# One sort tile in 32 leaves GpSimd's scatter: its 128 rows are stored one by one from ScalarE's and SyncE's queues

## The chip, the core and the metric

The kernel runs on one core of one Trainium2 chip. The metric is device time of one execution in microseconds (us); lower is better. The engines in this text: PE (TensorE), DVE (VectorE), ACT (ScalarE), POOL (GpSimd) and SP (SyncE, which here only loads registers and issues transfers). A "q" behind an engine's name in a row (SPq) means its sequencer, the part that reads instructions and issues transfers.

## The reference, cut to what matters

A graph layer with attention over edges: 12,500 nodes with 64 features, 412,500 edges with 18 attributes. Per edge a key, a value and a query part are computed, then a softmax over the edges of each source node, a weighted sum per node, a residual and a layer norm.

```python
qkv = x @ qkv_w + qkv_b                      # q, k: 4 heads x 8, v: 4 heads x 16
qe = q[s] * scale + (edge_attr @ q_rpe_w + q_rpe_b)
ke = k[t] + (edge_attr @ k_rpe_w + k_rpe_b)
ve = v[t] + (edge_attr @ v_rpe_w + v_rpe_b)
compat = einsum('ehd,ehd->eh', qe, ke)
m = segment_max(compat, s); ex = exp(compat - m[s]); den = segment_sum(ex, s)
out = segment_sum(ve * (ex / (den[s] + 1e-16)), s)
x = layernorm(x + out)
```

## The kernel before, in words

The program has three stages. `tables_stage` makes the table of keys and values per node (`kv_dram`), the ids of all edges and the place at which each node's edges begin. `sort_stage` goes over all edges and writes one record of 104 floats (416 bytes: four partial logits, key, value) per edge to `rec_dram`, at a row computed on the chip, so that the edges of a node lie together. `attend_stage` reads the records by node and does the softmax, the sums and the layer norm.

The change is in `sort_stage`. A **tile** is 128 edges, one per partition. A **unit** is four tiles (512 edges); there are 808 units, 3,223 tiles of them real. Two units are a **pair**, which is loaded together; there are 404 pairs. Every engine runs its own list of units in order (`steps`, or `pair_steps` for SP): 16 units written out, then a loop whose body holds 8 units (4 pairs), then 8 units written out. Engines meet through semaphores (`wait_ge`, `then_inc`); nothing else sets the order.

What one unit `u` costs each engine:

- SP, once per pair (`load_loop`): it waits until PE has finished the features (`feats`) of the pair that used the buffers four pairs earlier, then issues three transfers: `edge_in` (attributes), `ids_b` (ids, 768 KB) and `w_in` (64 rows of `kv_dram`, at a row number that `value_load` brings from SBUF into a register: a TENSOR_LOAD).
- PE (`tensor_loop`): three groups of matmuls, `ps_cnt` (counts), `ps_look` (where each edge's node stands) and `ps_feat` (features).
- ACT (`scalar_loop`): one pair of activations on 1,024 columns per unit (`lo_offsets` and `lo_turned` on even units, `dst_offsets` and `dst_turned` on odd ones), a copy `free_rec`, and `records`, the copy of `ps_feat` into `recs[j]`, j = u mod 8. `records` waits until the scatter of the unit that used `recs[j]` before, u - 8, has landed (`scattered[j]`).
- DVE (`vector_loop`): one-hot tables, `ranks`, `picks`, `place` (which makes `place_i`, the row number of each edge, and waits for `records`) and `total` (the logits in `recs`).
- POOL (`send_loop`): four indirect transfers per unit (L680), each scattering one tile's 128 records from `recs[j]` to the rows in `place_i[j]`. POOL sends unit u - 4 in its step u.

After the last scatter POOL waits for all of them and starts gathering records for `attend_stage`.

Of the kernel before, what the change touches and what calls it, by code (L numbers as in the profile page):

```python
# [11 lines left out]
I32 = mybir.dt.int32  # L12
ALU = mybir.AluOpType
# [3 lines left out]
P = 128  # L17
# [60 lines left out]
NPS = NU // PU  # L78
assert SMAX + SX + P <= CE and WP * WG == NCH and NCH % NU == 0 and WG % PU == 0 and NB % (2 * XG) == 0 and NT % 32 == 0
# [410 lines left out]
def sort_stage(nc, T, x, attr, dst_tiles, id_dram, kv_dram, rec_dram, qx_dram):  # L490
# [9 lines left out]
    with ExitStack() as ctx:  # L500
# [44 lines left out]
        qk = [sb(f"qk{i}", [P, CT, DH]) for i in range(NS)]  # L545

# [28 lines left out]
        true_sums, true_rows, true_based = sem("true_sums"), sem("true_rows"), sem("true_based")  # L575
        LOADS = {False: 16 * 3, True: 16 * 2}
# [3 lines left out]
        sent = [sum(u * CT + m < REAL_TILES for u in range(c, NCH, NU) for m in range(CT)) for c in range(NU)]  # L580
# [4 lines left out]

        def steps(eng, step, head=True):

            for u in range(HEAD if head else 0):
                step(u, u % NU, u // NU)
            with eng.Fori(HEAD // NU, NCH // NU - 1) as it:  # L590
                for j in range(NU):
                    step(NU * it + j, j, it)
            for u in range(NCH - NU, NCH):
                step(u, u % NU, u // NU)

        def pair_steps(eng, step):

            for q in range(HEAD // PU):
                step(q, q % NPS, q // NPS)
            with eng.Fori(HEAD // NU, NCH // NU - 1) as it:  # L600
                for j in range(NPS):
                    step(NPS * it + j, j, it)
            for q in range(NP - NPS, NP):
                step(q, q % NPS, q // NPS)

# [27 lines left out]
        def load_loop(sp, general):  # L633
            z = UNITS[general]
            if general:
                sp.dma_start(dst_i[:, :], dst_tiles).then_inc(dst_in, 16)

            def step(q, j, turn):
# [9 lines left out]
                if not general:  # L648
                    w = sp.value_load(win_row[0:1, at_q], min_val=0, max_val=NN - WIN)
                    sp.dma_start(w_in[j][0:WIN, 0:KV], kv_dram[bass.ds(w, WIN), :]).then_inc(loaded[j], 16)  # L650
                    if starts(q, 2 * NPS) and q >= NPS:
                        for k in parts_at(q - NPS):
                            x_part_in(sp, k)
                    if isinstance(q, int) and q >= NP - NPS:
# [3 lines left out]
                        for k in parts_at(q - (NP - NPS)):  # L658
                            rows_part_out(sp, k)

            pair_steps(sp, step)

        def send_loop(pool, general):
# [9 lines left out]
            def send(u, j):  # L673
# [9 lines left out]
            def step(u, j, turn):  # L683
# [1008 lines left out]
```

## Time and profile before

| what | us |
|---|---|
| median of 3 runs | 4795.01 (4794.69 to 4797.51) |
| profiled execution, first to last instruction (its span) | 4790.5 |
| busy within the span: PE / DVE / POOL / ACT | 3946.2 / 3942.4 / 3551.7 / 2673.6 |
| first scatter of the sort issued, last one issued | 120.1, 4204.2 |

The span is that of one profiled execution; the page gives no other time for it. The runs' times lie 4.2 to 7.0 us above that span, the median 4.5 us. The sort takes about 85% of it. No engine is busy throughout, so the shares do not say which one sets the pace: that is read from who waits for whom.

### The profile page before, as it was taken

The numbers are of one execution on the slowest core, as the hardware profiler recorded it, in microseconds if no ns is written. First come the engines' busy times: TensorE is split into PE (matmuls) and PEld (weight loads), VectorE is DVE, ScalarE is ACT, GpSimd is POOL, SyncE is SP. The second block draws the span as 40 slices with busy tenths as digits, with TensorE's granted clock in tenths as the row PEclk, the third lists the DMA queues.
The fourth block names the chain that finished last, engine by engine and source line by source line (L and its number), as shares of the span: only waits on it lengthen the run. The fifth ranks groups of instructions, "written<-read, shape, count | busy, mean of one in ns | idle before, by whom it ended". The sixth has DMA issues, their size and how long they took to land. (4 is left out here: it accounts for less than half of the span.)

```text
span 4790.5 us, 81050 instructions
## 1 busy us (share of the span) xinstructions
PE 3946.2 (82%) x18881; PEld 3597.3 (75%) x18881; DVE 3942.4 (82%) x17278; ACT 2673.6 (56%) x5384; POOL 3551.7 (74%) x3666
## 2 busy tenths in 40 slices
PE   7898888888888888888888888888888888669997
PEld 6887777777777777777777777777777777657775
DVE  7898888888888888888888888888888888769998
ACT  3665555555555555555555555555555555425566
POOL 1677777777777777777777777777777777767887
PEclk6555555555555555555555555555555555579999
DMA  7543333333333333333333333333333333689996
GB/s 194 161 138 131 131 131 131 128 127 130 131 131 131 129 126 130 131 131 131 131 126 128 131 131 131 131 129 127 130 131 131 131 131 128 131 321 385 371 360 256
DMA packets 319201, 759.44 MB, mean 159 GB/s; under 512 B 139232, under 2 KB 197487, under 8 KB 305995
## 3 DMA queue, kind: packets, MB, share of 16 engines
q1 hardware_dynamic: 195605, 385.17, 24.0%
q0 software_dynamic: 123520, 373.41, 21.8%
q8 instruction: 28, 0.46, 0.0%
q14 instruction: 48, 0.39, 0.0%
HBM read 570.54 MB, written 187.75 MB: 158 GB/s over the span
## 5 line engine op out<-in xcount | busy, mean ns | idle before, releaser
L680 POOL DMA_INDIRECT rec_dram<-recs,place_i x3223 | 3091.2, 959 | 1005.3 <-issue 982.8
L844 PE MATMUL ps_feat<-w_in,edge_in 83*128 83x128 f32 x6464 | 1662.2, 439 | 677.5 <-ACT recs L857 676.8
L844 PEld LDWEIGHTS ps_feat<-w_in,edge_in 83*128 83x128 f32 x6464 | 1441.5, 328 | 850.6 <-issue 491.7
L826 PE MATMUL ps_look<-free_rec,lo_hotT 128*128 128x98 f32 x6464 | 1610.1, 431 | 2.5 <-ACT lo_hotT L879 2.5
L719 DVE SCALAR_TENSOR_TENSOR matches<-ids_b,digit,ps_const 128x128 bf16<-128x128 int16 (+3 forms) x3232 | 1570.0, 541 | 0.0
L826 PEld LDWEIGHTS ps_look<-free_rec,lo_hotT 128*128 128x128 f32 x6464 | 1473.8, 333 | 2.8 <-ACT lo_hotT L879 2.8
L857 ACT ACTIVATE recs<-ps_feat 128x512 f32<-128x512 f32 x808 | 481.7, 596 | 1686.0 <-DMA rec_dram<-recs,place_i 1680.0
L740 DVE SCALAR_TENSOR_TENSOR place_i<-first,rank 128x4 int32<-128x4 f32 x808 | 131.4, 163 | 739.7 <-ACT recs L857 739.5
L729 DVE CUSTOM_DVE_ANT_0 picked<-hi_hot,ps_look 128x98 f32<-128x98 bf16 x3232 | 630.2, 251 | 3.3 <-PE ps_look L826 3.3
L704 DVE TENSOR_TENSOR lo_hot<-digit,ps_const 128x1024 bf16<-128x1024 f32 x404 | 490.3, 1214 | 0.0
L879 ACT ACTIVATE lo_hotT<-lo_hotT,one 128x1024 f32<-128x1024 f32 x404 | 463.0, 1146 | 0.1
L874 ACT ACTIVATE lo_hotT<-ids_b,minus_p 128x1024 f32<-128x1024 int16 x404 | 460.7, 1140 | 4.2 <-DMA w_in<-kv_dram 4.2
L890 ACT ACTIVATE edge_in<-edge_in,one 64x1024 f32<-64x1024 f32 x404 | 463.0, 1146 | 0.0
L884 ACT ACTIVATE edge_in<-ids_b,minus_p 64x1024 f32<-64x1024 int16 x404 | 459.0, 1136 | 0.0
L816 PE MATMUL ps_cnt<-hi_hot,lo_hot 128*128 128x98 bf16 x3232 | 431.4, 285 | 25.9 <-DVE hi_hot L706 25.7
L1390 PE MATMUL ps_sum<-msg_all,ident 128*128 128x256 f32 (+2 forms) x1890 | 430.2, 384 | 18.9 <-issue 9.0
L1390 PEld LDWEIGHTS ps_sum<-msg_all,ident 128*128 128x128 f32 x1890 | 359.5, 194 | 111.8 <-DVE msg_all L1651 44.9
L816 PEld LDWEIGHTS ps_cnt<-hi_hot,lo_hot 128*128 128x128 bf16 x3232 | 375.0, 148 | 79.6 <-DVE hi_hot L706 27.7
L706 DVE TENSOR_TENSOR hi_hot<-digit,ps_const 128x784 bf16<-128x784 f32 x404 | 389.4, 964 | 0.0
L729 DVE DVE_READ_ACCUMULATOR2_ANT first<- 128x1 f32 x3232 | 266.3, 82 | 0.0
L719 DVE DVE_READ_ACCUMULATOR matches<-ids_b,digit,ps_const 128x1 f32 x3232 | 265.9, 82 | 0.0
L1568 ACT ACTIVATE ps_prob<-ps_lg,neg 128x36 f32<-128x36 f32 (+25 forms) x392 | 102.7, 262 | 250.6 <-DVE neg L1483 250.6
(191 smaller groups left out, 2563.5 us busy)
## 6 DMA issues: line engine op xcount, KB each, us to landing
ids_b<-id_dram SPq DMA_DIRECT2D x404, 768.0 KB
rec_dram<-recs,place_i POOLq DMA_INDIRECT x3223, 2.2
edge_in<-in_attr SPq DMA_DIRECT2D x404, 72.0 KB
w_in<-kv_dram SPq DMA_DIRECT2D x404, 24.0 KB
qx_dram<-qx SPq DMA_DIRECT2D x7, 679.0 KB, 13.1
kv_dram<-kvt SPq DMA_DIRECT2D x14, 336.0 KB, 3.6
xt<-in_xT SPq DMA_DIRECT2D x14, 224.0 KB, 3.7
qx<-in_x SPq DMA_DIRECT2D x7, 448.0 KB
```

Source lines behind the costliest of these rows:

```text
L680: pool.indirect_dma_start(rec_dram[:, :], bass.IndirectOffsetOnAxis(place_i[j][:, m:m + 1], 0), recs[j][:, m, 0:ROW], None).then_inc(scatt ...
L704: dve.tensor_tensor(lo_hot[j][:, :, :], digit[j][:, 0, :].unsqueeze(2).broadcast_to((P, PT, P)), ps_const[:, 0:1, :].broadcast_to((P, PT, ...
L719: last = dve.scalar_tensor_tensor(matches[j % NS][:, junk:junk + before], ids_b[jp][:, 1, first_edge:first_edge + before], digit[jp][:, 2, ...
L729: ins = dve.tensor_tensor_reduce(out=picked[j % NS][:, m, :], in0=hi_hot[j // PU][:, j % PU * CT + m, :], in1=ps_look[j % NS][:, m, 0:NB], ...
L816: last = nc.tensor.matmul(ps_cnt[:, 0:NB], lo_hot[jp][:, j % PU * CT + m, :], hi_hot[jp][:, j % PU * CT + m, :], start=False, stop=False, ...
L826: last = nc.tensor.matmul(ps_look[j % NS][:, m, 0:NB], lo_hotT[jp % 2][:, edges_of(j, m)], free_rec[j % 2][:, :], start=True, stop=True)
L844: last = nc.tensor.matmul(ps_feat[j % 2][:, m, :], edge_in[jp][0:K_ROWS, tile], w_in[jp][0:K_ROWS, :], start=True, stop=True)
L857: act.activation(recs[j][:, :, K0:REC + DH], ps_feat[j % 2][:, :, :], ACT.Copy).then_inc(kv_copied, 1)
L874: act.activation(lo_hotT[jp % 2][:, :], ids_b[jp][:, 0, :], ACT.Abs, bias=minus_p[:, 0:1]).then_inc(lo_off, 1)
L879: act.activation(lo_hotT[jp % 2][:, :], lo_hotT[jp % 2][:, :], ACT.Relu, scale=-1.0, bias=one[:, 0:1]).then_inc(lo_hotT_made, 1)
L890: act.activation(edge_in[jp][0:WIN, :], edge_in[jp][0:WIN, :], ACT.Relu, scale=-1.0, bias=one[0:WIN, 0:1]).then_inc(dst_hotT_made, 1)
L1390: last = nc.tensor.matmul(ps_sum[i][:, 0:n, :], ident[:, :], msg[i][:, k:k + n, :], start=(k == 0), stop=(k + SUM >= s), skip_group_check= ...
```

## The change

In the loop 16 units now make a body (`BODY`), and 32 units are written out ahead of it. Of every 8 units the first one (units 0 and 8 of each body) sends only three of its four tiles by POOL. The fourth tile, `recs[0][:, 3]`, is the **single** tile; there are 100 of them. For each:

- DVE turns the 128 row numbers into byte offsets with two small operations (`times_13`, `to_bytes`: times 13, shifted left by 5, that is times 416).
- SP copies the 128 records into one of two buffers `held` and the offsets to DRAM (`stage`), and one pair later brings the offsets back as one row of 128 numbers in one partition (`fetch`).
- ACT then takes 64 of the rows, 8 in each of 8 units: at the start of its step it loads 8 offsets into registers with one TENSOR_LOAD (`row_numbers`), and issues four one-row transfers behind the first and four behind the second of the two activations on 1,024 columns. SP takes the other 64, 16 in each of 4 pairs behind its three loads, after one TENSOR_LOAD of 16 registers. With two single tiles per 16 units, every unit of ACT and every pair of SP in the loop carries such rows.
- `records` for buffer 0 now also waits for `staged`, and POOL waits at the end for the last rows.
- SP loads the eight window numbers of a body with one TENSOR_LOAD instead of one each.

```diff
+BODY = 16
+APART = BODY // 2
+SINGLE = (0, APART)
+N_SINGLE = 2 * (NCH // BODY)
+BY_ACT, BY_SP = 64, 64
+ACT_ROWS = 8
+SP_ROWS = 16
+STAGE, FETCH, SP_FROM = 6, 7, 8
+ACT_FROM = 9
+ROW_BYTES = ROW * 4
...
+        held = [sb(f"held{i}", [P, ROW]) for i in range(2)]
+        rec_bytes = rec_dram.rearrange("r f -> (r f)").unsqueeze(0).bitcast(U8)
...
+        UNROLLED = max(BODY, 4 * NU)
+        TURNS = BODY // NU
-            with eng.Fori(HEAD // NU, NCH // NU - 1) as it:
-                for j in range(NU):
-                    step(NU * it + j, j, it)
+            with eng.Fori(UNROLLED // BODY, NCH // BODY) as it:
+                for k in range(BODY):
+                    step(BODY * it + k, k % NU, TURNS * it + k // NU, k, it)
...
+        def row_out(eng, at, row, i, landed):
+            at = eng.snap(at, min_val=0, max_val=(RROWS - 1) * ROW_BYTES)
+            eng.dma_start(rec_bytes[0:1, bass.ds(at, ROW_BYTES)],
+                          held[i][row:row + 1, :].bitcast(U8)).then_inc(landed[row % 2], 16)
...
+            def stage(i, n, body):
+                sp.wait_ge(offset_made, n + 1)
+                sp.sem_inc(sp_passed, 1)
+                sp.wait_ge(totalled, APART * n + 1)
+                sp.sem_inc(sp_passed, 1)
+                if not (isinstance(body, int) and body < 1):
+                    rows_landed(sp, i, body)
+                sp.dma_start(held[i][:, :], recs[0][:, CT - 1, 0:ROW]).then_inc(staged, 16)
+                sp.dma_start(offset_dram[i].rearrange("(p a) -> p a", a=1), offset[i][:, :]).then_inc(staged, 16)
+            def fetch(i, n):
+                sp.wait_ge(staged, 32 * n + 32)
+                sp.dma_start(offset_row[i][:, :], row_of(offset_dram[i])).then_inc(rowed, 16)
+            def rows_out(i, n, k):
+                if k == 0:
+                    sp.wait_ge(rowed, 16 * n + 16)
+                    sp.sem_inc(sp_passed, 1)
+                first = BY_ACT + SP_ROWS * k
+                sp.load(rows, offset_row[i][0:1, first:first + SP_ROWS])
+                for r in range(SP_ROWS):
+                    row_out(sp, rows[r], first + r, i, sp_rows_out[i])
...
-                    w = sp.value_load(win_row[0:1, at_q], min_val=0, max_val=NN - WIN)
+                        if k == 0:
+                            sp.load(windows, win_row[0:1, bass.ds(APART * it, APART)])
+                        w = sp.snap(windows[k], min_val=0, max_val=NN - WIN)
...
             pair_steps(sp, step)
+            if not general:
+                for q in range(NP, NP + APART):
+                    singles(*in_body(q, APART, None, None))
...
+                single = not general and single_in(*in_body(u, BODY, k, it), BODY, 0)
                 for m in range(CT):
+                    if single and m == CT - 1:
+                        continue
                     pool.indirect_dma_start(rec_dram[:, :], bass.IndirectOffsetOnAxis(place_i[j][:, m:m + 1], 0),
                                             recs[j][:, m, 0:ROW], None).then_inc(scattered[j], 16)
...
+                dve.tensor_single_scalar(thirteen[:, :], place_i[0][:, CT - 1:CT], 13, ALU.mult).then_inc(scaled_13, 1)
+                dve.tensor_single_scalar(offset[i][:, :], thirteen[:, :], 5, ALU.logical_shift_left).then_inc(offset_made, 1)
...
+                    if j == 0:
+                        singles = sum(first < k for first in SINGLE)
+                        act.wait_ge(scattered[j], 16 * (CT * TURNS - 2) * it + 16 * (CT * (k // NU) - singles))
+                        act.wait_ge(staged, 64 * it + 32 * singles)
...
+            def row_numbers(i, n, part):
+                if part == 0:
+                    act.wait_ge(rowed, 16 * n + 16)
+                    act.sem_inc(act_passed, 1)
+                act.load(rows, offset_row[i][0:1, ACT_ROWS * part:ACT_ROWS * part + ACT_ROWS])
...
+                if single:
+                    rows_out(*single, 0, ACT_ROWS // 2)
                 act.wait_ge(counted, z + u + 1)
                 act.activation(free_rec[(j + 1) % 2][:, :], ps_cnt[:, 0:NB], ACT.Copy).then_inc(table_ready, 1)
...
+                if single:
+                    rows_out(*single, ACT_ROWS // 2, ACT_ROWS)
```

SP's queue, one pair in the loop of the kernel before: the three loads, with the register load for the window and the address computations (ISA) ahead of them.

```order
L642 ISA
L644 ISA
L644 DMA edge_in<-in_attr 18x8x128
L647 ISA
L647 DMA ids_b<-id_dram 128x3072
L649 ISA
L649 TENSOR_LOAD win_row
L649 ISA x2
L650 ISA
L650 DMA w_in<-kv_dram 64x96
```

The same place in the changed kernel, a pair with a `fetch` at its end (`offset_row` holds the 128 byte offsets, `held` the records).

```order
L734 ISA
L736 ISA
L736 DMA edge_in<-in_attr 18x8x128
L739 ISA
L739 DMA ids_b<-id_dram 128x3072
L746 ISA
L747 DMA w_in<-kv_dram 64x96
L714 TENSOR_LOAD offset_row
L658 DMA rec_dram<-held 1x416 x16
L706 ISA
L707 DMA offset_row<-offset_dram 1x128
```

Behind the three loads stand one register load and 16 stores of 416 bytes; the register load and two address computations ahead of `w_in` are gone. A register copy that `snap` makes ahead of every store is not printed.

ACT's queue, one odd unit in the loop of the kernel before, from the first activation on 1,024 columns to `records` of the unit before.

```order
L884 ACTIVATE edge_in<-ids_b,minus_p 64x1024
L905 REGISTER_ALU
L906 ACTIVATE free_rec<-ps_cnt 128x98
L890 ACTIVATE edge_in<-edge_in,one 64x1024
L856 REGISTER_ALU
L857 ACTIVATE recs<-ps_feat 128x4x128
```

The same unit in the changed kernel.

```order
L1043 TENSOR_LOAD offset_row
L1021 ACTIVATE edge_in<-ids_b,minus_p 64x1024
L658 DMA rec_dram<-held 1x416 x4
L1066 REGISTER_ALU
L1067 ACTIVATE free_rec<-ps_cnt 128x98
L1027 ACTIVATE edge_in<-edge_in,one 64x1024
L658 DMA rec_dram<-held 1x416 x4
L990 REGISTER_ALU
L991 REGISTER_ALU
L994 ACTIVATE recs<-ps_feat 128x4x128
```

The register load stands ahead of the unit's first activation, four stores stand between it and `free_rec`, and four more ahead of `records`.

## Rows read from the trace of the kernel before

**Rows 1.** Longest waits: engine and line, waited for, us in total, times, longest.

```profile
ACT recs L857 <- DMA rec_dram<-recs,place_i: 1680.0, 763, 7.3
POOL rec_dram L680 <- issue: 982.8, 3205, 5.9
DVE place_i L740 <- ACT recs L857: 739.5, 391, 5.0
PE ps_feat L844 <- ACT recs L857: 676.8, 692, 5.9
SPq L643 <- PE ps_feat L844: 2881.7, 400, 13.2
```

**Rows 2.** POOL's scatters in the stretch 2000 to 3000 us, grouped by line.

```profile
L680 POOL DMA_INDIRECT rec_dram<-recs,place_i x791 | 758.6, 959 | 241.2 <-issue 241.2
```

**Rows 3.** POOL in order of time: start, us, the idle time before in brackets.

```profile
2000.24 0.96 POOL L680 DMA_INDIRECT rec_dram<-recs,place_i  x1 [0.30 <-issue]
2001.51 0.97 POOL L680 DMA_INDIRECT rec_dram<-recs,place_i  x1 [0.30 <-issue]
...
4204.23 0.96 POOL L680 DMA_INDIRECT rec_dram<-recs,place_i  x1 [0.30 <-issue]
4205.50 0.98 POOL L1102 DMA_INDIRECT qx<-qx_dram,node_i  x1 [0.30 <-issue]
```

**Rows 4.** Groups that end other engines' waits, 2000 to 3000 us: busy, mean ns, idle.

```profile
L857 ACT ACTIVATE recs<-ps_feat 128x512 f32<-128x512 f32 x197 | 117.6, 597 | 428.5 <-DMA rec_dram<-recs,place_i 428.5
L740 DVE SCALAR_TENSOR_TENSOR place_i<-first,rank 128x4 int32<-128x4 f32 x198 | 32.5, 164 | 187.8 <-ACT recs L857 187.8
L844 PE MATMUL ps_feat<-w_in,edge_in 83*128 83x128 f32 x1584 | 408.7, 440 | 173.8 <-ACT recs L857 173.5
```

**Rows 5.** SP's queue in the loop, in order of time: start, us.

```profile
2006.79 0.34 SPq L644 DMA_DIRECT2D edge_in<-in_attr  x1
2007.32 0.35 SPq L647 DMA_DIRECT2D ids_b<-id_dram  x1
2008.75 0.49 SPq L650 DMA_DIRECT2D w_in<-kv_dram  x1
2016.90 0.35 SPq L644 DMA_DIRECT2D edge_in<-in_attr  x1
```

**Rows 6.** SP's queue, small transfers of the first stage, issued straight after each other.

```profile
14.29 0.25 SPq L236 DMA_DIRECT2D w_attr<-in_k_rpe_b  x1
14.58 0.27 SPq L235 DMA_DIRECT2D w_attr<-in_v_rpe_w  x1
14.90 0.25 SPq L236 DMA_DIRECT2D w_attr<-in_v_rpe_b  x1
15.19 0.27 SPq L235 DMA_DIRECT2D w_attr<-in_q_rpe_w  x1
```

**Rows 7.** SP's queue, first pairs of the sort, written out without a loop.

```profile
106.05 0.33 SPq L644 DMA_DIRECT2D edge_in<-in_attr  x1
106.43 0.38 SPq L647 DMA_DIRECT2D ids_b<-id_dram  x1
107.89 0.53 SPq L650 DMA_DIRECT2D w_in<-kv_dram  x1
108.47 0.54 SPq L644 DMA_DIRECT2D edge_in<-in_attr  x1
109.06 0.35 SPq L647 DMA_DIRECT2D ids_b<-id_dram  x1
110.38 0.49 SPq L650 DMA_DIRECT2D w_in<-kv_dram  x1
```

**Rows 8.** ACT in order of time, one unit in the loop.

```profile
2003.84 0.60 ACT L857 ACTIVATE recs<-ps_feat 128x512 f32<-128x512 f32 x1 [1.54 <-DMA rec_dram<-recs,place_i]
2004.34 1.14 ACT L884 ACTIVATE edge_in<-ids_b,minus_p 64x1024 f32<-64x1024 int16 x1
2005.38 0.23 ACT L906 ACTIVATE free_rec<-ps_cnt 128x98 f32<-128x98 f32 x1
2005.51 1.15 ACT L890 ACTIVATE edge_in<-edge_in,one 64x1024 f32<-64x1024 f32 x1
2009.39 0.60 ACT L857 ACTIVATE recs<-ps_feat 128x512 f32<-128x512 f32 x1 [2.73 <-DMA rec_dram<-recs,place_i]
```

**Rows 9.** SP's queue at the end of the sort.

```profile
4143.77 0.59 SPq L628 DMA_DIRECT2D qx_dram<-qx  x1
4144.40 5.94 SPq L998 DMA_DIRECT2D more_dram<-more_i  x1
4160.06 0.23 SPq L1000 DMA_DIRECT2D more<-more_dram  x1
```

More of the change, by code:

```diff
@@ L12 @@
 I32 = mybir.dt.int32
+U8 = mybir.dt.uint8
 ALU = mybir.AluOpType
@@ L579, in sort_stage @@
         PART = NB // PARTS
-        sent = [sum(u * CT + m < REAL_TILES for u in range(c, NCH, NU) for m in range(CT)) for c in range(NU)]
+        sent = [sum(u * CT + m < REAL_TILES for u in range(c, NCH, NU) for m in range(CT)) - (N_SINGLE if c == 0 else 0) for c in range(NU)]
         UNITS = {False: 0, True: NCH}
@@ L596, in pair_steps, with in_body, single_in, rows_landed @@
         def pair_steps(eng, step):
-            for q in range(HEAD // PU):
+            for q in range(UNROLLED // PU):
                 step(q, q % NPS, q // NPS)
-            with eng.Fori(HEAD // NU, NCH // NU - 1) as it:
-                for j in range(NPS):
-                    step(NPS * it + j, j, it)
+            with eng.Fori(UNROLLED // BODY, NCH // BODY) as it:
+                for k in range(APART):
+                    step(APART * it + k, k % NPS, TURNS * it + k // NPS, k, it)
             for q in range(NP - NPS, NP):
                 step(q, q % NPS, q // NPS)
+        def in_body(at, size, k, it):
+            return (at % size, at // size) if it is None else (k, it)
+        def single_in(k, it, size, back):
+            for i, first in enumerate((0, size // 2)):
+                if (first + back) % size == k:
+                    body = it - (first + back) // size
+                    n = 2 * body + i
+                    if isinstance(n, int) and not 0 <= n < N_SINGLE:
+                        return None
+                    return i, n, body
+            return None
+        def rows_landed(eng, i, specials):
+            for by, outs in ((BY_ACT, act_rows_out[i]), (BY_SP, sp_rows_out[i])):
+                for landed in outs if by else ():
+                    eng.wait_ge(landed, 16 * (by // 2) * specials)
+        def all_rows_landed(eng):
+            for i in range(2):
+                rows_landed(eng, i, N_SINGLE // 2)
+        def row_out(eng, at, row, i, landed):
+            at = eng.snap(at, min_val=0, max_val=(RROWS - 1) * ROW_BYTES)
+            eng.dma_start(rec_bytes[0:1, bass.ds(at, ROW_BYTES)],
+                          held[i][row:row + 1, :].bitcast(U8)).then_inc(landed[row % 2], 16)
         def pair_of(j, turn):
@@ L636, in load_loop, with singles, step @@
                 sp.dma_start(dst_i[:, :], dst_tiles).then_inc(dst_in, 16)
-            def step(q, j, turn):
+            windows = [sp.alloc_register(f"window{general}{k}") for k in range(APART)]
+            rows = [sp.alloc_register(f"sp_row{general}{k}") for k in range(SP_ROWS)]
+            def stage(i, n, body):
[18 more added lines that the diff above has]
+                    row_out(sp, rows[r], first + r, i, sp_rows_out[i])
+            def singles(k, it):
+                for k_out in range(BY_SP // SP_ROWS):
+                    found = single_in(k, it, APART, SP_FROM + k_out)
+                    if found:
+                        rows_out(found[0], found[1], k_out)
+                found = single_in(k, it, APART, STAGE)
+                if found:
+                    stage(*found)
+                found = single_in(k, it, APART, FETCH)
+                if found:
+                    fetch(*found[0:2])
+            def step(q, j, turn, k=None, it=None):
                 if starts(q, NPS) and not general:
@@ L762, in step @@
                 total(u - 3, at(3))
+                if single:
+                    to_bytes(*single[0:2])
                 if not ends(u, 2):
@@ L904, in step @@
                         dst_offsets(ahead)
+                if single:
+                    rows_out(*single, 0, ACT_ROWS // 2)
                 act.wait_ge(counted, z + u + 1)
@@ L929, in scalar_loop @@
             steps(act, step)
+            for u in range(NCH, NCH + APART):
+                single = single_rows(*in_body(u, BODY, None, None))
+                if single:
+                    row_numbers(*single)
+                    rows_out(*single, 0, ACT_ROWS)
             records(NCH - 1, (NCH - 1) % NU, NCH // NU - 1)
```

85 lines of the change are left out of this document (70 added, 15 removed).

## The prediction

> **What bounds the kernel now.** I read the waits first, because no engine is busy all the time. Three of the four longest close a chain [rows 1]: DVE's `place` and PE's features wait for ACT's copy into `recs`, and that copy waits, 763 times, until the scatter that used the same buffer eight units earlier has landed. POOL's own entry has no engine behind it: 982.8 us of "issue" in 3205 pieces, 0.31 us each, which is a fixed gap between two scatters. Grouped over 1000 us of the loop, POOL's 791 scatters have 758.6 us busy and 241.2 us of that gap and nothing else [rows 2]: together 999.8 us. So POOL alone sets the pace, (758.6 + 241.2) / 791 = 1.264 us per tile, 5.06 us per unit, 10.11 us per pair. In order of time the same pace is seen from one start to the next, up to the last scatter at 4204.23, and 1.27 us later the next stage's first gather starts [rows 3]. A scatter taken from POOL is therefore worth its full 1.264 us, as long as another engine does not take over.
>
> How far the others are from that, by their waits in the same stretch [rows 4]: ACT waits 428.5 us in 197 units, 2.18 us per unit, DVE 187.8 / 198 = 0.95 us, PE 173.8 / 198 = 0.88 us. SP is mostly idle: 2.45 us from the start of its first load to the end of its third in a pair of 10.11 us [rows 5].
>
> **What is removed.** One scatter in 32: 100 x 1.264 = 126.4 us. POOL then needs 31 x 1.264 = 39.2 us per 8 units: 4.90 us per unit, 9.80 us per pair. PE and DVE need 5.06 - 0.88 = 4.18 and 5.06 - 0.95 = 4.11 us per unit, so the new pace is still POOL's for them. DVE's two operations on one column are about the size of `place`'s 0.164 us (four columns): some 0.35 us per 8 units, against 8 x 0.95 us of waits less the 1.3 us that the new pace takes away. They cost nothing.
>
> **What is added on SP.** Sixteen rows, one register load and a quarter of the three extra transfers per pair.
>
> - One row: no one-row store to a computed address stands in the trace. The nearest are SP's one-row loads of the first stage, 0.25 us long and, alternating with small 18-row loads, 0.29 to 0.32 us from start to start [rows 6]. Below, 0.23 us, the one-row transfer at the sort's end [rows 9]. Above, 0.54 us: `edge_in` when it follows another transfer at once [rows 7]. I take 0.30 us, and 0.04 us for the register copy ahead of it (the gap between two issues in the same rows): 0.34 us, 16 of them 5.4 us.
> - One register load: between `ids_b`'s end and `w_in`'s start lie 1.08 us in the loop [rows 5] and 0.97 us at 109.41 [rows 7]. One address computation is 0.14 us: the gap ahead of `ids_b` is 0.19 us in the loop, where there is one, and 0.05 where there is none. With four of them in the loop, three outside and 0.04 us ahead of the transfer, a load of one register is about 0.5 us. For 16 registers the bounds are 0.5 us (the reply comes once) and 8 us (each is a load of its own). I take 0.5 us plus 0.04 per further register, 1.1 us, because one instruction asks for all of them; this is the weakest number here.
> - The rest: the old three loads less one register load and two computations, 2.45 - 0.5 - 0.28 = 1.7 us; a third of a microsecond for `stage` and `fetch` (three transfers of 0.35 us, with their waits, per four pairs); 0.1 us for the shared window load.
>
> Sum: 1.7 + 5.4 + 1.1 + 0.4 = 8.6 us per pair, under 9.8. SP keeps up, with 1.2 us to spare; at 0.12 us per further register instead of 0.04 that is used up.
>
> The Trainium skill weighs against this: Runtime: NRT & Kernel Launch, section Instruction fetch mechanics, puts a TENSOR_LOAD at about 200 ns per register even in bulk. It speaks of loads from HBM, these are from SBUF, and no run here shows more than one register. By its figure 16 registers would be about 3.2 us by estimate and SP's sum 10.7 us, over the old pace.
>
> **What is added on ACT.** Eight rows, 2.7 us, and a register load of eight, 0.8 us by the same price (0.5 to 4 us). ACT's own chain is 2.82 us per unit, from `recs` at 2003.84 to the end of its last activation at 2006.66 [rows 8]. The four stores stand behind activations that occupy ACT for 1.04 us each before the next one starts; if the queue issues while the activation runs, each group shows only 1.36 - 1.04 = 0.32 us, and the register load 0.8 - 0.5 = 0.3 us beyond the `recs` copy. Address computations now uncovered: some 0.35 us (two and a half per unit). Sum: 2.8 + 0.6 + 0.3 + 0.35 = 4.1 us, under 4.90. If nothing runs beside the activations it is 2.8 + 2.7 + 0.8 = 6.3 us. I take the first. No row of the trace shows a transfer issued from ACT.
>
> The Trainium skill's Perfetto Trace Analysis, section Per-engine timelines, says that the sequencer pushes an activation into a queue and is then free for the next instruction. By that the 4.1 us holds, and not the 6.3.
>
> **What is added elsewhere.** ACT's first register load of a single tile waits for `fetch`, which SP reaches only behind its 16 rows; I expect ACT to stand there a few us per 8 units. Nothing on POOL waits for that at once: POOL sends units that ACT copied four or more units, some 20 us, earlier. At the sort's end SP has 4205.50 - 4160.06 = 45 us between its last transfer and POOL's first gather [rows 3, 9]. Its last four groups, 4 x (5.4 + 1.1) = 26 us, fit, even with a delay like the 5.94 us of a transfer behind the big stores to `qx_dram` [rows 9]. POOL's extra waits at the end are under 1 us.
>
> **Sum.** 4790.5 - 126.4 = 4664 us of span; the median stands 4.5 us above the span, so 4669 us.
>
> **The rivals.**
>
> 1. SP becomes the bound, and the kernel is slower. Each register of a load costs its own round trip. The point of decision: SP's pair reaches POOL's old 10.11 us when the 16-register load takes 2.6 us, 0.14 us per further register. For it: one register costs 0.5 us, so the price need only be over a quarter of that. Against it: one instruction, one tile row. At half of the single load's price, 0.25 us per register, the load is 4.25 us, the pair 11.75 us, and 404 pairs lose 404 x 1.64 = 663 us: about 5460 us. At 0.18 us the pair is 10.7 us: 4795 + 404 x 0.6 = 5040 us.
> 2. ACT becomes the bound: by the same load (8 registers at 0.25 us, 2.25 us: 5.55 us per unit, 808 x 0.49 = 396 us more, 5190 us), or because its queue stands still while an activation runs: 6.3 us, 808 x 1.25 = 1010 us more, 5800 us. A milder form is that ACT's and SP's transfers take turns in one issuing unit: 32 rows of 0.25 us and three loads of 0.34, 0.35 and 0.49 us are 9.2 us per pair, just within 9.8, but at 0.28 us each they are over 10.1.
> 3. Part of the gain: SP or ACT lands between 9.8 and 10.1 us per pair. Then 4680 to 4785 us.
> 4. The tile is taken from POOL, but the time comes back, in ACT's wait for `fetch` or at the end of the sort: within 10 us of 4795. Against it: POOL's store of finished units.
>
> **How the numbers follow.** The forecast has 0.50, rival 3 0.09, no change (rival 4, or SP exactly at the old pace) 0.06, slower 0.35 (rival 1 about 0.22, rival 2 about 0.13). Faster by over 0.2%, about the least that a measurement of this kernel can tell from no change (below 4785): 0.59; within 0.2%: 0.06; slower: 0.35. The likeliest case by itself is 4660 to 4680 us. To hold 8 in 10 the range takes in rivals 3 and 4 and somewhat under half of the slower cases, those with a register price up to about 0.17 us: 4660 to 5000 us.
>
> **What would show it.** Right: POOL's scatters in the loop still 1.264 us apart without other waits, three instead of four in every eighth unit; ACT's longest wait still the scatter; SP still waiting for PE's features in every pair; one-row stores of 0.25 us on both queues. Wrong by rival 1: SP never waits for features, PE and ACT wait for `ids_b` or `w_in`, and the gap between `w_in` and the first row of a pair is 3 us or more instead of about 1. Wrong by rival 2: ACT's activations on 1,024 columns start long after their inputs are ready and POOL waits for `place_i` or `recs`. The forecast falls with a row store of over 0.41 us on SP ((9.8 - 3.2) / 16), with an activation that does not run beside the stores, or with a register price above 0.12 us.

## The result and the profile after

The changed kernel takes 5831.11 us (median of 4 runs, 5822.75 to 5856.03) where the kernel before takes 4794.85 (4 runs, 4793.63 to 4797.51) on the same chip: a ratio of 1.217, 95% interval 1.2144 to 1.2195. It is slower by 1036 us. The forecast was 4669, the range ended at 5000.

The waits of the changed kernel: engine and line, what it waited for, us in total, times, longest.

```profile
PE ps_cnt L943 <- ACT free_rec L1067: 1703.5, 643, 34.1
DVE place_i L847 <- ACT recs L994: 1660.1, 408, 23.9
ACT edge_in L1021 <- DMA offset_row<-offset_dram: 1166.5, 95, 34.1
POOL rec_dram L784 <- DVE recs L852: 1116.9, 149, 22.3
POOL rec_dram L784 <- issue: 800.6, 2485, 11.4
SPq L735 <- PE ps_feat L971: 375.8, 120, 5.6
SPq L712 <- DMA offset_row<-offset_dram: 140.7, 50, 4.6
```

Before, ACT stood 1680 us behind POOL's scatters and POOL behind nothing [rows 1]. Now no row has ACT waiting for a scatter. POOL waits for DVE, DVE and PE for ACT, and ACT for the transfer that brings the offsets back (L707, `fetch`). SP's wait for features, 2881.7 us in 400 pairs before [rows 1], has shrunk to 375.8 us in 120. SP and ACT are where the time must be. POOL's scatters over the whole run (busy, mean ns; idle time behind the bar):

```profile
L784 POOL DMA_INDIRECT rec_dram<-recs,place_i x3123 | 2993.1, 958 | 2129.6 <-DVE recs L852 1116.9
```

The scatter itself kept its size, 958 ns against 959 [rows 2], and 100 are gone, as forecast. SP's queue of the changed kernel in order of time (start, us):

```profile
3001.84 0.31 SPq L736 DMA_DIRECT2D edge_in<-in_attr  x1
3002.34 0.38 SPq L739 DMA_DIRECT2D ids_b<-id_dram  x1
3002.93 0.52 SPq L747 DMA_DIRECT2D w_in<-kv_dram  x1
3005.07 6.08 SPq L658 DMA_DIRECT2D rec_dram<-held  x16
3011.73 0.53 SPq L702 DMA_DIRECT2D held<-recs  x1
3012.31 0.58 SPq L703 DMA_DIRECT2D offset_dram<-offset  x1
3013.25 0.33 SPq L736 DMA_DIRECT2D edge_in<-in_attr  x1
...
3016.60 9.45 SPq L658 DMA_DIRECT2D rec_dram<-held  x16
3026.18 0.23 SPq L707 DMA_DIRECT2D offset_row<-offset_dram  x1
3029.38 0.31 SPq L736 DMA_DIRECT2D edge_in<-in_attr  x1
...
3105.07 0.31 SPq L736 DMA_DIRECT2D edge_in<-in_attr  x1
```

From 3001.84 to 3105.07 are eight pairs: 12.9 us per pair, where the kernel before took 10.11 [rows 5] and the forecast put SP at 8.6. Sixteen rows take 6.08 us; between the end of `w_in` and the first row lie 1.62 us (the load of 16 registers). In the pair behind the staging (the copies of records and offsets, L702 and L703) the same sixteen rows take 9.45 us, and the fetch, issued 13.9 us after the offsets were sent off, stands behind them. ACT over the same time:

```profile
3015.19 0.60 ACT L994 ACTIVATE recs<-ps_feat 128x512 f32<-128x512 f32 x1 [0.29 <-issue]
3031.52 1.15 ACT L1021 ACTIVATE edge_in<-ids_b,minus_p 64x1024 f32<-64x1024 int16 x1 [15.73 <-DMA offset_row<-offset_dram]
3031.66 1.78 ACTq L658 DMA_DIRECT2D rec_dram<-held  x4
...
3035.22 0.60 ACT L994 ACTIVATE recs<-ps_feat 128x512 f32<-128x512 f32 x1 [0.38 <-issue]
...
3039.57 0.60 ACT L994 ACTIVATE recs<-ps_feat 128x512 f32<-128x512 f32 x1 [0.31 <-issue]
...
3044.04 0.60 ACT L994 ACTIVATE recs<-ps_feat 128x512 f32<-128x512 f32 x1 [0.59 <-issue]
```

ACT stands 15.73 us for the fetch and then needs 4.35 and 4.47 us per unit with its eight rows. PE and DVE stop with it, and SP's next pair needs the features that PE has not made. The waits form a ring: ACT for SP's fetch, PE for ACT, SP for PE.

### The profile page after: what moved, and what is told of

Same layout as the page of the kernel before. It is cut to its first block and busy times, and to the rows that moved or that the text cites. A ratio compares the mean times of both kernels' runs of the same rounds, so it can differ in the third digit from the quotient of the medians.

```text
span 5827.8 us, 120440 instructions
## 1 busy us (share of the span) xinstructions
PE 3928.5 (67%) x18881; PEld 3527.2 (61%) x18881; DVE 3958.6 (68%) x17478; ACT 2857.1 (49%) x5384; POOL 3455.9 (59%) x3566
## 5 line engine op out<-in xcount | busy, mean ns | idle before, releaser
L784 POOL DMA_INDIRECT rec_dram<-recs,place_i x3123 | 2993.1, 958 | 2129.6 <-DVE recs L852 1116.9
L971 PE MATMUL ps_feat<-w_in,edge_in 83*128 83x128 f32 x6464 | 1616.1, 432 | 11.4 <-ACT recs L994 10.0
L943 PE MATMUL ps_cnt<-hi_hot,lo_hot 128*128 128x98 bf16 x3232 | 410.4, 278 | 1753.9 <-ACT free_rec L1067 1703.5
L943 PEld LDWEIGHTS ps_cnt<-hi_hot,lo_hot 128*128 128x128 bf16 x3232 | 240.0, 128 | 1987.3 <-ACT free_rec L1067 1882.3
L1021 ACT ACTIVATE edge_in<-ids_b,minus_p 64x1024 f32<-64x1024 int16 x404 | 463.8, 1148 | 1283.0 <-DMA offset_row<-offset_dram 1166.5
L1067 ACT ACTIVATE free_rec<-ps_cnt 128x98 f32<-128x98 f32 x808 | 204.3, 253 | 549.0 <-issue 526.5
## 6 DMA issues: line engine op xcount, KB each, us to landing
qx_dram<-qx SPq DMA_DIRECT2D x7, 679.0 KB, 12.9
```

The costliest lines, as they stand in the source:

```text
L943: last = nc.tensor.matmul(ps_cnt[:, 0:NB], lo_hot[jp][:, j % PU * CT + m, :], hi_hot[jp][:, j % PU * CT + m, :], start=False, stop=False, ...
L971: last = nc.tensor.matmul(ps_feat[j % 2][:, m, :], edge_in[jp][0:K_ROWS, tile], w_in[jp][0:K_ROWS, :], start=True, stop=True)
L1021: act.activation(edge_in[jp][0:WIN, :], ids_b[jp][0:WIN, 2, :], ACT.Abs, bias=minus_p[0:WIN, 0:1]).then_inc(dst_off, 1)
```

## The experiments

Theory: SP's queue is over POOL's pace because the terms of its sum were too small, and on top ACT stands for the fetch. Rivals: the longer loop bodies; ACT's own rows; a load of registers priced per register; the transfers of both queues holding each other up. Each edit is against the changed kernel unless it says otherwise; E10, E11 and E13 have several runs; the others are single runs, with the kernel before run on the same chip, so that a few us tell nothing in them.

**E1, the longer bodies alone.** No single tiles; the body of 16 units, the 32 units ahead of it and the shared load of window numbers stay.

```diff
-SINGLE = (0, APART)
+SINGLE = ()
-N_SINGLE = 2 * (NCH // BODY)
+N_SINGLE = 0
```

> The changed kernel without any single tile: POOL scatters all four tiles of every unit, no rows, no stage, no fetch. What is left of the change is the loop body of 16 units, 32 units written out ahead of it, and one load of eight window numbers per body. Three theories. Wait theory (ACT stands in its queue until the offsets of a single tile are fetched, which SP does behind its 16 rows): 4795 us, within 10. SP theory (SP's own work per pair is longer than POOL's pace): 4795 us too. Code theory (the longer loop bodies are fetched anew in each turn, 923 packets on an instruction queue instead of 48): slower by several hundred us, with those packets still there.

4793.11 us against 4793.54. The loop's form costs nothing. But the code of the rows is not in this kernel: the instruction queue (packets, MB, share of 16 engines' span) carries 923 packets in the changed kernel and 57 in E1. So E1 leaves the price of the longer code open; E8 and E14 show some of it.

```profile
q14 instruction: 923, 7.56, 0.5%
q14 instruction: 57, 0.46, 0.0%
```

**E2, ACT's rows four units later.**

```diff
-ACT_FROM = 9
+ACT_FROM = 13
```

> The changed kernel with ACT_FROM 13 instead of 9: ACT takes its 64 rows of a single tile four units later, when the offsets should have landed. Wait theory: ACT's waits for offset_row (1166 us in 95 waits) go to under 100 us and the time to about 4670 us, POOL's new pace. SP theory: ACT's waits go as well, but SP's pair of 10.6 to 11.4 us without waits stays, so 4990 to 5310 us, with SP hardly waiting for PE's features. Code theory: no change, about 5800 us.

5352.6 us, 478 less than the changed kernel. ACT no longer waits for the fetch, but for the staging:

```profile
ACT recs L994 <- DMA offset_dram<-offset: 915.5, 99, 26.4
```

SP waits for features 24.7 us in all, so PE no longer holds it up, and (5352.6 - 4795) / 404 + 10.11 = 11.49 us per pair is its own pace. Its wait for the fetched offsets is in that, 187.2 us in 58 times, and the time is 43 us over the SP theory's range. The sixteen rows behind a staging are not slowed here:

```profile
3004.05 0.58 SPq L703 DMA_DIRECT2D offset_dram<-offset  x1
3008.30 6.51 SPq L658 DMA_DIRECT2D rec_dram<-held  x16
```

**E3 and E4, one queue's rows alone.** In both POOL scatters all four tiles again, and the rows go to a tensor that nothing reads, so that only their cost remains. E3 has ACT's 64 rows, with SP's staging and fetch; E4 has SP's 64 rows with staging and fetch, and none on ACT.

```diff
-        rec_bytes = rec_dram.rearrange("r f -> (r f)").unsqueeze(0).bitcast(U8)
+        rec_bytes = spare_dram.rearrange("r f -> (r f)").unsqueeze(0).bitcast(U8)
...
-                    if single and m == CT - 1:
-                        continue
```

> POOL scatters all four tiles of every unit; ACT's 64 rows of each single tile are stored as well, to a scratch tensor that nobody reads; SP does stage and fetch but no rows. It prices ACT's share alone at POOL's old pace. Wait theory: without 16 rows ahead of it the fetch is early, ACT hardly waits, 4795 us within 15. SP theory: the same. If ACT's eight rows and register load are too much by themselves (ACT over 5.06 us per unit): slower, 5000 us or more. Code theory: slower by some hundred us.

> POOL scatters all four tiles of every unit; SP's 64 rows of each single tile are stored as well, to a scratch tensor that nobody reads; ACT stores no rows and loads no offsets. It prices SP's share alone. Wait theory: no ACT wait for offsets is left, so 4795 us within 15. SP theory: SP needs 10.6 us or more per pair against 10.11, so 4990 to 5310 us, with SP hardly ever waiting for PE's features. Code theory: slower by some hundred us in any case.

E3: 4806.19 us against 4793.54, so ACT's rows, the staging and the fetch together cost 13 us while POOL sets the pace. E4: 5305.14, 512 more than before. SP alone makes that, with its wait for the fetched offsets in it (156.5 us); it waits for features 22.6 us in all. Its eight pairs from 3001.62 to 3092.80 are 11.40 us each, and 404 x (11.40 - 10.11) = 521. Sixteen rows take 6.07 to 6.57 us with ACT issuing nothing, as in the changed kernel where no staging stands ahead: the two queues do not take turns in one issuing unit.

**E5 and E10, half the dose.** Only unit 0 of each body has a single tile (50 in place of 100). E5 keeps ACT's start; a second kernel starts ACT's rows four units later, and E10 is that kernel again with several runs.

```diff
-SINGLE = (0, APART)
+SINGLE = (0,)
-N_SINGLE = 2 * (NCH // BODY)
+N_SINGLE = NCH // BODY
```

> Half the dose: only unit 0 of each body of 16 units has a single tile (50 instead of 100), stored as in the changed kernel, ACT from the ninth unit on. SP theory, with the rows of the SP-only run: 8 pairs need 13.7 us of loads, 6.4 of register loads, 25.2 of rows, 2.9 of gaps between pairs, 2.1 of stage and fetch, 3.6 of waiting for the offsets and 3.7 at the loop's end, 57.6 us or 7.2 per pair, under POOL's 9.96: SP waits for PE's features again in nearly every pair, and the time is 4795 - 50 x 1.264 = 4732 us. Wait theory: ACT stands some 8 us for each of the 50 offsets, but POOL's store of 20 us hides it between two single tiles 80 us apart, so 4732 too; where it is not hidden up to 5100 us.

> The half dose with ACT_FROM 13: ACT takes the rows four units later. SP theory: the same 4732 us as the half dose with ACT_FROM 9, within 10. Wait theory: faster than that run by what ACT's waits cost there, down to 4732 us.

> The half dose with ScalarE's rows four units later (50 units of 800 with a tile that GpSimd leaves out), timed against the kernel before. Theory: 50 scatters of 1.264 us less, nothing else on the path: 4733 to 4741 us where before is 4795, ratio 0.987 to 0.989. Rival (the single look at 4737 was chance): within 0.5% of before.

E5: 4745.21 us against 4799.45. The later start: 4737.42, and in E10 4732.34 (4 runs), ratio 0.9871, 95% interval 0.9854 to 0.9887. That is 62 to 65 us for 50 scatters of 1.264 us, 63.2. The two waits that tell the bound, in E10:

```profile
SPq L734 <- PE ps_feat L970: 1208.2, 202, 13.2
ACT recs L993 <- DMA rec_dram<-recs,place_i: 898.8, 407, 10.3
```

ACT waits for POOL again and SP for PE. The price of a scatter is right, and the whole of it comes where SP carries rows in half of its pairs.

**E6, no register copy ahead of a row.** The transfer takes its address from the loaded register itself.

```diff
-            at = eng.snap(at, min_val=0, max_val=(RROWS - 1) * ROW_BYTES)
+            at = bass.RuntimeValue.of_register_unchecked(at, min_val=0, max_val=(RROWS - 1) * ROW_BYTES)
```

> The changed kernel without the register copy ahead of each of the 12,800 row stores; the store takes the loaded register itself. It prices the copy. SP theory: SP's row falls from 0.39 us from start to start to about 0.33, 7.7 us less in 8 pairs of 91, so SP needs 10.4 us per pair instead of 11.4 and the time falls by some 400 us, to 5350 to 5450 us with ACT's wait for the offsets still in it. Wait theory: the fetch stands behind 16 rows that are 1 us shorter, so about 100 us less.

5436.75 us, 394 less. Sixteen rows on SP now take 5.07 to 5.54 us where nothing disturbs them, 0.32 us each; the copy, 0.03 us long in the trace, cost 0.06. ACT's wait for the fetch stays (1313.2 us, 95 times).

**E7, the rows split anew.** Without copies, 80 rows on ACT (10 per unit) and 48 on SP (12 per pair), ACT four units later.

```diff
-BY_ACT, BY_SP = 64, 64
-ACT_ROWS = 8
-SP_ROWS = 16
+BY_ACT, BY_SP = 80, 48
+ACT_ROWS = 10
+SP_ROWS = 12
```

> The full dose with SP's work cut: no register copies, ACT stores 80 rows of a single tile (10 per unit) and SP 48 (12 per pair), and ACT starts four units later. SP theory: 13.7 + 10.4 + 31.7 + 2.9 + 4.1 + 7.3 = 70 us in 8 pairs, 8.8 per pair, under 9.8; ACT about 4.4 us per unit, under 4.9; so POOL sets the pace again and the time is 4665 to 4680 us. If SP's price is not what bounds the changed kernel: no better than the run with ACT_FROM 13, 5350 us.

5732.16 us: the theory that SP's relief would bring the gain fell. SP does wait again (features, 1533.0 us in 351 pairs), but ACT now needs 11.5 us per pair. Its load of ten registers (count; ns least, median, most):

```profile
L1045 ACTq TENSOR_LOAD <-offset_row x800: 1155/2363/4533, 175.5 to 5123.1; - x160
```

ACT's load of eight in the changed kernel has a median of 0.737 us, SP's load of sixteen 1.437 us. In six units one after the other the loads of ten take 1.19, 2.55, 1.24, 2.57, 1.26 and 2.43 us: short where the first number stands at a multiple of 16 bytes, long where it stands 8 bytes off.

**E8 and E9, other loads for the same split.** Against E7: E8 loads 12 registers from a multiple of 16 bytes; E9 loads 20 in every second unit.

```diff
-                act.load(rows, offset_row[i][0:1, ACT_ROWS * part:ACT_ROWS * part + ACT_ROWS])
+                start = ACT_ROWS * part // 4 * 4
+                act.load(rows, offset_row[i][0:1, start:start + 12])
```

```diff
+                if part % 2 == 0:
+                    act.load(rows, offset_row[i][0:1, ACT_ROWS * part:ACT_ROWS * part + 2 * ACT_ROWS])
```

> As the split of 80 and 48 rows, but ScalarE loads 12 registers from a byte offset that is a multiple of 16 and takes its 10 row numbers from among them. In the split its loads of 10 registers took 1.19 to 1.26 us in odd units, where the first number stands at a multiple of 16 bytes, and 2.43 to 2.57 us in even ones, where it stands 8 bytes off. Theory A (the place of the first number doubles the load): every load takes about 1.2 us, ScalarE's unit falls from 5.7 to 4.9 to 5.2 us (limit 4.90), the time to 4680 to 4880 us. Theory B (the number of registers, or the unit in which it stands, makes the load long): loads of 2.4 us stay in the even units, and the time stays at 5650 to 5800 us.

> As the split of 80 and 48 rows, but ScalarE loads 20 row numbers in every second unit, each time from a multiple of 16 bytes, for two units of 10 rows. Theory (each queue holds the pace as soon as its own sum stays under GpSimd's new 9.80 us per pair, and the whole gain then comes): one load of 1.5 to 1.9 us per pair in place of 3.7, ScalarE's pair from 11.5 to 9.5 to 10.0 us, SyncE's near 9; GpSimd is the bound again and the time is 4670 to 4760 us. Rival (the row stores of both queues hold each other or GpSimd's scatters up, whatever the sums): over 4850 us although no queue's sum passes 9.8.

E8: 5230.29 us. The loads fall to a median of 0.987 us, in even units too, so the long load of E7 belongs to where it begins (the number of registers changed too, but E7's short loads have ten); the time is 350 us over what I expected with that. ACT's quiet pairs take 9.9 us, just over the limit of 9.80, but (5230 - 4795) / 404 + 10.11 = 11.2 is the mean, so something stops it in between. The trace shows where: ahead of `digit`, ACT's first activation in a body, once per body ("issue": ACT waits for nothing that the profile shows).

```profile
3061.25 0.22 ACT L1004 ACTIVATE digit<-digits 128x24 f32 x1 [11.31 <-issue]
```

On the mean of 40 bodies this pause is 11.0 us in E8, 9.7 in E7, 3.1 in the changed kernel and 2.3 in E9; E1 has none. Fifty pauses of 11.0 are 550 us by estimate, enough for what is missing. The pauses are long where the offsets left for DRAM 2 to 6 us earlier (E8, E7, and E11 below), short where that was 40 us ago (E9) or more (the changed kernel).

E9: 4962.32 us. One load of 1.46 us per pair, ACT's pairs 8.7 to 9.3 us where it waits for nothing, and still not the 4670 to 4760 of the theory. SP sets the pace again (it waits for features 32.1 us in all), and 439.7 us of its time are the wait for the fetched offsets.

**E11, SP's rows one pair later.** Against E9: a pair of loads lies between the fetch and SP's wait for it.

```diff
-STAGE, FETCH, SP_FROM = 6, 7, 8
+STAGE, FETCH, SP_FROM = 6, 7, 9
```

> As the run with one load of 20 for two units of ScalarE, but SyncE begins its rows one pair later, so that a pair of loads lies between its fetch of the offsets and its wait for them. Measured there: this wait 439.7 us in all, 98 times, SyncE's queue never idle but 32 us (so it is still the bound), ScalarE's pair 9.0 us where it waits for nothing. Theory (a full dose gives the full gain once both queues' sums are under 9.80 us per pair): SyncE's pair falls by some 1.1 us, below 9.80, SyncE waits for free slots again, GpSimd sets the pace, and the time is 4665 to 4740 us (ratio 0.973 to 0.989). Rival (the stores of the two queues and the scatters hold each other up, so that sums of quiet stretches do not add up): 4800 to 4960 us, with row stores still slow after each staging.

4930.28 us (5 runs), ratio 1.0285, interval 1.0271 to 1.0299: the time lies in the rival's range. What is left shows in the stretch behind a staging whose offsets left at 3020.48. The columns behind stretch and length are the busy us of PE, weight load, DVE, ACT and POOL with their counts, the granted clock, the share of the DMA engines and GB/s:

```profile
3022.00:3023.00 1.00, 0.90 (x4) 0.65 (x4) 1.00 (x7) 0.47 (x1) 0.69 (x2) 0.50 0.30 72
3023.00:3024.00 1.00, 1.00 (x7) 1.00 (x7) 1.00 (x2) 0.00 (x0) 0.69 (x2) 0.50 2.54 48
3024.00:3025.00 1.00, 0.60 (x3) 0.30 (x2) 1.00 (x3) 0.00 (x0) 0.69 (x2) 0.50 0.23 8
3025.00:3026.00 1.00, 0.00 (x0) 0.00 (x0) 1.00 (x11) 0.00 (x0) 0.86 (x1) 0.50 1.43 88
```

The share counts a packet's whole time in the stretch in which it starts, so a few long ones lift it over 1, though the stretches move only 8 to 88 GB/s: seven packets of 6,144 bytes of the id loads start between 3023 and 3024 and take 5.2 us each on the mean, where 64 of them at 3030 take 0.23. ACT does nothing from 3022.47 on and starts again at 3029.71, at the start of a body:

```profile
3029.71 0.22 ACT L1004 ACTIVATE digit<-digits 128x24 f32 x1 [7.24 <-issue]
```

This pause is 7.3 us on the mean of 40 bodies, against E9's 2.3: the offsets now leave just ahead of it, which takes back part of what the later start of SP's rows gives.

**E12 and E13, the way of the offsets.** Against E11: E12 stores the 128 offsets a second time, into a DRAM tensor that nothing reads, and waits for both. E13 has no way through DRAM: the column of offsets goes straight into the row on one partition, and the fetch is gone.

```diff
                 sp.dma_start(offset_dram[i].rearrange("(p a) -> p a", a=1), offset[i][:, :]).then_inc(staged, 16)
+                sp.dma_start(twice_dram[i].rearrange("(p a) -> p a", a=1), offset[i][:, :]).then_inc(staged, 16)
```

```diff
-                sp.dma_start(offset_dram[i].rearrange("(p a) -> p a", a=1), offset[i][:, :]).then_inc(staged, 16)
+                sp.dma_start(offset_row[i][0:1, :], offset[i][:, :]).then_inc(staged, 16)
...
-                sp.wait_ge(staged, 32 * n + 32)
-                sp.dma_start(offset_row[i][:, :], row_of(offset_dram[i])).then_inc(rowed, 16)
```

> As the run with SyncE's rows a pair later (4930 us), but the 128 offsets, four bytes from each partition, are stored to DRAM twice, the second time into a tensor that nothing reads; the waits for the staging wait for both. Theory (these small packets keep all 16 DMA engines busy: after each store of offsets the engines' share is about 1.0 for some 2 us at 0 to 4 GB/s, and row stores and code behind them come late): a second store costs another 1.5 to 4 us of everything for each of the 100 single tiles, the time is 5080 to 5330 us. Rival (what the stores of offsets cost is their issue on SyncE alone, 0.6 us each, and SyncE still waits 351.6 us for features): 4930 to 4990 us.

> As the run with SyncE's rows a pair later (4930 us), but the 128 offsets go from their column straight into the row on one partition that the registers are loaded from, with no way through DRAM and no fetch. Theory A (four-byte writes into DRAM are what is slow): the share of 1.0 without bytes is gone, row stores keep 0.33 us throughout, GpSimd sets the pace again or nearly: 4670 to 4800 us. Theory B (128 packets of four bytes are slow wherever they go): the stretch of full engines stays, only the fetch is saved: 4850 to 4930 us.

E12: 4971.9 us, 42 more, within the rival's range: the theory that every such store stops the engines anew fell. A second store costs about its issue, and whatever slows the first, the second goes through beside it. E13: 4682.82 us (4 runs), ratio 0.9771, interval 0.9755 to 0.9787. It is 247 us under E11 and 110 under before, with the full dose. Its waits, and the stretch behind a staging whose offsets left at 3029.78:

```profile
SPq L736 <- PE ps_feat L972: 801.7, 347, 7.8
ACT recs L995 <- DMA rec_dram<-recs,place_i: 206.7, 204, 3.4
POOL rec_dram L785 <- issue: 924.9, 2974, 11.6
POOL rec_dram L785 <- DVE recs L853: 34.1, 83, 2.9
```

```profile
3031.00:3032.00 1.00, 0.54 (x5) 0.54 (x6) 1.00 (x5) 0.84 (x2) 0.70 (x2) 0.50 0.20 37
3032.00:3033.00 1.00, 1.00 (x6) 1.00 (x7) 0.54 (x2) 0.65 (x2) 0.69 (x2) 0.50 0.76 246
3033.00:3034.00 1.00, 1.00 (x6) 1.00 (x6) 0.58 (x3) 1.00 (x3) 0.70 (x1) 0.50 0.94 350
```

In this stretch the share goes with the bytes again and ACT works on. The start of a body, which it does not hold, comes at 3076.75, behind the next staging, and is short too (3.8 us on the mean of 40 bodies):

```profile
3076.75 0.22 ACT L1003 ACTIVATE digit<-digits 128x24 f32 x1 [4.20 <-issue]
```

POOL waits for almost nothing but its own gap: over 1000 us of the loop its scatters are busy 758.5 us, as in [rows 2]. POOL is the bound with 31 tiles in 8 units.

**E14, that alone.** The changed kernel with only E13's edit: 64 rows each, the copies and the starts as they were.

> The changed kernel (5831 us) with one edit only: the offsets go straight into the row on one partition, with no DRAM tensor and no fetch; both queues keep 64 rows, the copies ahead of the rows and their starting places. Theory A (the way through DRAM holds transfers up and ScalarE waits for its fetch; the rows themselves cost SyncE 6.1 to 6.5 us and 1.5 us of loads per pair whatever else): ScalarE's wait for the offsets (1166.5 us) falls below 100 us, SyncE's queue stays the bound at 10.2 to 10.8 us per pair, the time is 4830 to 5080 us. Theory B (the rows alone put SyncE at 12.9 us per pair and the detour is a small part): over 5400 us. Theory C (the rows cost little once the detour is gone, GpSimd sets the pace): under 4760 us.

5100.3 us: 731 of the 1036 us are the way through DRAM (store, fetch and the waits for both). The time is above theory A's range by 20. SP's queue, with its wait for features:

```profile
SPq L734 <- PE ps_feat L970: 27.0, 7, 7.1
```

```profile
3009.71 0.33 SPq L735 DMA_DIRECT2D edge_in<-in_attr  x1
3010.24 0.38 SPq L738 DMA_DIRECT2D ids_b<-id_dram  x1
3010.82 0.55 SPq L746 DMA_DIRECT2D w_in<-kv_dram  x1
3013.01 6.55 SPq L658 DMA_DIRECT2D rec_dram<-held  x16
3022.55 0.32 SPq L735 DMA_DIRECT2D edge_in<-in_attr  x1
...
3026.58 6.13 SPq L658 DMA_DIRECT2D rec_dram<-held  x16
3033.08 0.32 SPq L735 DMA_DIRECT2D edge_in<-in_attr  x1
...
3096.40 0.33 SPq L735 DMA_DIRECT2D edge_in<-in_attr  x1
```

SP is full, at (3096.40 - 3009.71) / 8 = 10.84 us per pair, and 404 x (10.84 - 10.11) = 295 us, where 5100 - 4795 = 305 were measured. Between the last row and the next pair's first load lie 0.37 us, and 2.99 at the end of a body (up to 3022.55): 2.6 us more, in 50 bodies 130 of the 305 us by estimate. By ACT the offsets are still late (487.0 us, 95 times, where theory A had under 100), which costs nothing more while SP sets the pace.

## Why the prediction was wrong, by its steps

**POOL sets the pace, 1.264 us per tile, 126.4 us for 100 tiles: right.** E10 gives 63 us for 50, E13 110 for 100. E13's 4683 is 14 us from the forecast; ACT stands there 172.8 us, 46 times, at the start of a body, 3.8 us each, which may be the rest; that was not tried apart.

**The sum for SP, 8.6 us per pair with a limit of 9.8: wrong, and this step decided.** Term by term, from E14's eight pairs and the changed kernel:

| term, us per pair | forecast | measured |
|---|---|---|
| three loads | 1.7 | 1.62 |
| 16 rows | 5.4 | 6.34 |
| load of 16 registers, with the gap ahead | 1.1 | 1.63 |
| staging, window load, gaps between pairs, end of the body | 0.4 | 1.25 |
| sum without the way through DRAM (E14) | 8.6 | 10.84 |
| the same with it (E2) | 8.6 | 11.49 |

Without the way through DRAM no single condition of the forecast is broken: a row took 6.34 / 16 = 0.40 us, not over 0.41, and a further register (1.437 - 0.737) / 8 = 0.09 us, not 0.12. Three terms were 0.5 to 0.9 us too small each, and the spare of 1.2 us was meant for one of them. The gaps between pairs and at the end of a body I had not priced at all.

**"A third of a microsecond for `stage` and `fetch`": the term that was furthest off.** Taken away by itself it gives 731 us (E14 against the changed kernel), 1.8 us per pair. I priced three issues. What they cost is when they land: ACT waits for them, SP waits for its own fetch in order, with its loads behind (140.7 us in the changed kernel, 187.2 in E2), and in the changed kernel the rows behind a staging are slowed.

**"A few us per 8 units" for ACT's wait, hidden by POOL's store: wrong.** It was 1166.5 / 95 = 12.3 us per 8 units, and E2, which takes it away, gains 478. The 20 us of finished units would cover such a wait if they were made up again before the next one; as I read it they are not, since SP, on whose pairs new units depend, has no time to spare and waits for the features that ACT holds up. So the 1036 us are, in steps, 305 for SP's queue without the way through DRAM (E14), 252 for that way on SP's queue (E2 against E14; 187 of them SP's wait for its fetch), and 478 for the ring of waits (the changed kernel against E2). Of the 478, SP's waits for features are 351 (375.8 less 24.7); the rows behind a staging are some 130 by estimate, as they take 7.87 us there and 6.55 in E2 on the mean between 600 and 3600 us.

**ACT's sum, 4.1 us per unit: right, if 0.3 us small.** It takes 4.35 to 4.49 in E14 where it waits for nothing, and E3 costs 13 us. The pause at the start of a body, 3.1 us in the changed kernel, was not in it. The four stores go out while the activation runs, as the Trainium skill's Perfetto Trace Analysis, section Per-engine timelines, has it; rival 2 falls, its milder form too (E4).

**Rival 1 had the place, SP, but not the mechanism.** Its price, 0.14 us and more per register, was not reached. The Trainium skill's figure in Runtime: NRT & Kernel Launch, section Instruction fetch mechanics, about 200 ns per register, does not agree with 0.09 either; it speaks of loads from HBM. And the rival's sign, that SP would never wait for features, was not to be seen in the changed kernel (375.8 us): in a ring of waits everybody waits a little. Only the runs in which it does not hold SP up show SP full: E2, E4 and E14 (24.7, 22.6 and 27.0 us).

**The end of the sort: no sign of a cost** (E13). The longer bodies had no term in the forecast. Their form costs nothing (E1), but with the rows' code in them ACT and SP stop once per body; POOL's pace hides that in E13, within the 14 us above, and SP's sum in E14 does not.

## What to carry to other kernels

Price a staged value by when it lands and who stands in order behind it, not by its issues; and never let two engines wait for each other's next step in the same turn of a loop. If a queue's sum comes near the limit, as 8.6 to 9.8 here, and is made of bounds from other rows, count the gaps between its groups too, and try half the dose: here half of the change gave all of its share (0.987) and the whole of it cost 22%. Before giving up a change that fails, take the detour out: with the offsets moved straight within SBUF, no register copies, the rows split 80 to 48, loads of 20 registers on ACT and later starts of the rows, the full dose runs at 0.977.

## What the runs showed of the hardware that I had not expected

- Where 128 offsets of four bytes each are stored into DRAM among the row stores, other transfers are held up. Of the 6,144-byte packets of the id loads, 0.23 us at the median, those that take over 1 us between 600 and 3600 us number 1,835 in the changed kernel, 1,985 in E4 and 1,997 in E11 (up to 8.2 us); with the store into SBUF 60 (E13) and 19 (E14), before 3. The Trainium skill's DMA: Bandwidth & Descriptors, section Why small descriptors are slow (HBM only), says that transfers within SBUF are spared the penalty of small pieces; E13 and E14 agree. But in E10, with half of the stores and no rows of SP in the pair behind them, there are only 40, and a second store of the same kind costs only 42 us in 100 (E12), so it is not a price per packet; what it is stays open. Nor does it reach everything: the sixteen rows behind a staging take 9.45 us in the changed kernel, 6.51 in E2.
- With the rows' code in the loop ACT stands at the start of each body: 3.1 us in the changed kernel, 3.2 in E14 (means of 40 bodies), nothing in E1. It is 7.3 us in E11, 9.7 in E7 and 11.0 in E8, where the offsets left for DRAM 2 to 6 us before, and 3.8 in E13, where they went into SBUF 5 us before. I read it as the body's code being brought in anew and held up like the id loads; no run changes the code alone, so that is not shown.
- A load of ten registers takes 1.2 us from a multiple of 16 bytes and 2.5 us from 8 bytes off (E7), one of twelve 0.99 and one of twenty 1.46, both from a multiple of 16 (E8, E9). Why was not tried.
- A register copy of 0.03 us ahead of a one-row store costs 0.06 us on SP (E6), some 1 us per pair.
